# One of four copies of turned probabilities goes to ScalarE, with new orders on VectorE and ScalarE

## The diff under test

VectorE now copies the first halves of three units of a round, and ScalarE the first half of the round's first unit (u, a multiple of four) beside all four second halves. One semaphore for each half becomes three: first halves by VectorE, first halves by ScalarE, second halves. VectorE takes its four mask passes in two pairs with the copies of u-2 and u-1 between them, and turns a finished output block after the fourth mask pass. ScalarE copies the second half of u-2 between the first two exponentials of a round. TensorE's order stays as it is.

```diff
+def dve_moves(units):
+    return units - act_moves(units)
+
+def act_moves(units):
+    return (units + ROUND - 1) // ROUND
...
     # ScalarE, move_pt(u, half)
-                if u in (4, 8):
+                if u in (4, 8) and half == 0:
                     for j in range(GH):
                         act.wait_ge(st_k[u // 4][j], STACKED)
                 slot, s = turned_to(u)
                 nc.scalar.copy(pT[slot][:, TPH * half:TPH * (half + 1), s],
-                               ps_t[T_BANK[u, half]][:, 0].rearrange("p (k n) -> p k n", k=TPH)).then_inc(pt_moved[half], 1)
+                               ps_t[T_BANK[u, half]][:, 0].rearrange("p (k n) -> p k n", k=TPH)
+                               ).then_inc(second_moved if half else first_by_act, 1)
...
     # ScalarE, a round; move(u) is move_pt(u, 1)
                 exponentials(u)
                 if q == 0:
                     copy_v(NT - LATE_V)
+                move(u - 2)
                 exponentials(u + 1)
                 if q == 0:
                     copy_v(NT - 1)
                 if q < WEIGH_FROM:
                     stage_full(EARLY_BLOCKS + q)
-                move(u - 2)
                 move(u - 1)
+                move_pt(u, 0)
                 move(u)
                 exponentials(u + 2)
                 move(u + 1)
                 exponentials(u + 3)
...
     # VectorE, a round; move(u) copies the first half of u
                 masked_max(u)
                 masked_max(u + 1)
+                move(u - 2)
+                move(u - 1)
+                masked_max(u + 2)
+                masked_max(u + 3)
                 n = finished(q)
                 if n is not None:
                     turn_blocks(n)
-                move(u - 2)
-                move(u - 1)
-                masked_max(u + 2)
-                move(u)
-                masked_max(u + 3)
                 move(u + 1)
...
     # TensorE, wait_bank: the half that lay in the bank three turns ago
-                    pe.wait_ge(pt_moved[last[1]], last[0] + 1)
+                    u, half = last
+                    if half:
+                        pe.wait_ge(second_moved, u + 1)
+                    elif u % ROUND:
+                        pe.wait_ge(first_by_dve, dve_moves(u + 1))
+                    else:
+                        pe.wait_ge(first_by_act, act_moves(u + 1))
...
+            def wait_moved(units, half):
+                if half:
+                    pe.wait_ge(second_moved, units)
+                else:
+                    pe.wait_ge(first_by_dve, dve_moves(units))
+                    pe.wait_ge(first_by_act, act_moves(units))
```

More of the change, by code:

```diff
@@ L267, in gnn_layer_kernel @@
         t_done = [sem(f"t_done{i}") for i in range(2)]
-        pt_moved = [sem(f"pt_moved{i}") for i in range(2)]
+        first_by_dve, first_by_act, second_moved = sem("first_by_dve"), sem("first_by_act"), sem("second_moved")
         pv_done = sem("pv_done")
@@ L732, in masked_max, with move_pt @@
                     op0=ALU.add, op1=ALU.min, accum_out=nmax[t // PAIR % 2][:, s, h:h + 1]).then_inc(max_done, 1)
-            def move_pt(u, half):
-                dve.wait_ge(t_done[half], u + 1)
+            def move_pt(u):
+                dve.wait_ge(t_done[0], u + 1)
                 if u >= 2 * GROUP_UNITS:
                     dve.wait_ge(pv_done, u // GROUP_UNITS - 1)
-                if u in (4, 8):
+                if u in (5, 9):
                     for j in range(GH):
@@ L742, in move_pt @@
                 slot, s = turned_to(u)
-                nc.vector.tensor_copy(pT[slot][:, TPH * half:TPH * (half + 1), s],
-                                      ps_t[T_BANK[u, half]][:, 0].rearrange("p (k n) -> p k n", k=TPH)).then_inc(pt_moved[half], 1)
+                nc.vector.tensor_copy(pT[slot][:, 0:TPH, s],
+                                      ps_t[T_BANK[u, 0]][:, 0].rearrange("p (k n) -> p k n", k=TPH)).then_inc(first_by_dve, 1)
             def invert_sums(i):
@@ L793, in move @@
                 if u >= 0:
-                    move_pt(u, 0)
+                    move_pt(u)
             for q in range(ROUNDS):
@@ L936, in turn_probs @@
                 last.then_inc(t_done[half], 1)
+            def wait_moved(units, half):
[4 more added lines that the diff above has]
+                    pe.wait_ge(first_by_act, act_moves(units))
             def weigh_values(n, half):
                 g = n % NG
-                pe.wait_ge(pt_moved[half], GROUP_UNITS * (n + 1))
+                wait_moved(GROUP_UNITS * (n + 1), half)
                 if half == 0:
@@ L960, in weigh_last_values @@
                     if k % TPH == 0:
-                        pe.wait_ge(pt_moved[k // TPH], LAST_UNITS + GH * (s + 1))
+                        wait_moved(LAST_UNITS + GH * (s + 1), k // TPH)
                     for j in range(GH):
```

## The computation

```python
h = maximum(layernorm(x), 0)
q, k, v = heads(h @ Wq + bq), heads(h @ Wk + bk), heads(h @ Wv + bv)
scores = einsum('bhqd,bhkd->bhqk', q, k) / sqrt(32) + beta * adj[:, None]
scores = where(adj[:, None] > 0, scores, -9e15)
out = x + einsum('bhqk,bhkd->bhqd', softmax(scores), v)
```

## The kernel as it stood

| | before |
|---|---|
| time, median of 3 (lowest to highest) | 239.19 us (239.07 to 239.39) |
| the profiled execution: its own time | 240.28 us |
| its span, slowest core (all cores) | 238.5 us (236.1 to 238.5) |
| TensorE matmul busy | 231.0 us (97%) |
| TensorE weight loads busy (overlap the matmuls) | 182.1 us (76%) |
| VectorE busy | 207.7 us (87%) |
| ScalarE busy | 177.3 us (74%) |
| GpSimd busy | 100.1 us (42%) |
| chain that ended last: share of TensorE | 94% |

### One profiled run, no edit

One profiled execution on the slowest core, in us unless ns is written; L12 is line 12 of the kernel. 1 busy time (PEld: TensorE's weight loads), 2 busy tenths in 40 slices (PEclk: granted clock), 3 DMA queues, 4 the chain that ended last, 5 costly groups with the idle time before them and its releaser, 6 DMA issues.

```text
span 238.5 us, 5575 instructions; the slowest of 8 cores (236.1 to 238.5 us)
## 1 busy us (share of the span) xinstructions
PE 231.0 (97%) x2048; PEld 182.1 (76%) x2048; DVE 207.7 (87%) x376; ACT 177.3 (74%) x318; POOL 100.1 (42%) x91
## 2 busy tenths in 40 slices
PE   7799998999999999999999999999999999999994
PEld 7777898988877877778777877778777887778773
DVE  2779983649999999999999999999999999999962
ACT  2267320368998889888988889888898889888870
POOL 2123699973099007859700195793000000505060
PEclk9999999999999999999999999999999999999999
DMA  5994499996330200030249654002230000033011
GB/s 124 271 333 123 106 252 244 244 240 151 75 49 2 91 0 3 2 92 1 96 62 191 152 99 102 16 3 33 36 56 14 1 4 1 13 54 68 5 25 45
DMA packets 32567, 20.73 MB, mean 87 GB/s; under 512 B 24662, under 2 KB 28252, under 8 KB 32540
## 3 DMA queue, kind: packets, MB, share of 16 engines
q1 hardware_dynamic: 30572, 15.13, 28.3%
q0 software_dynamic: 1968, 5.25, 7.9%
HBM read 9.31 MB, written 1.57 MB: 46 GB/s over the span
## 4 chain that ended last, share of the span: by engine, by line
PE 94%; DMA 3%; SPq 1%; issue 1%; DVE 1%; ACT 0%; DVEq 0%
PE ps_t L935 37%; PE ps_s L915 21%; PE ps_o L952 17%; PE ps_s L866 7%; DMA w_raw<-in_L_gnn_Wk 3%; PE ps_o L895 3%; PE ps_t L895 3%; PE ps_o L866 3%; PE ps_s L964 2%; PE ps_s L878 1%; SPq L321 1%; PE ps_t L833 1%; DVE x_res L789 0%; PE ps_o L833 0%; ACT wk L505 0%
## 5 line engine op out<-in xcount | busy, mean ns | idle before, releaser
L565 ACT ACTIVATE prob<-prob,nmax 128x1024 f32<-128x1024 f32 x96 | 109.7, 1149 | 12.0 <-DVE nmax L729 12.0
L729 DVE CUSTOM_DVE_ANT_0 prob<-ps_s,mask 128x1024 f32<-128x1024 f32 x96 | 114.9, 1217 | 1.3
L935 PEld LDWEIGHTS ps_t<-ident,prob 128*128 128x128 f32 x768 | 88.0, 141 | 19.0 <-ACT prob L565 8.6
L935 PE MATMUL ps_t<-ident,prob 128*128 128x128 f32 x768 | 100.6, 274 | 0.0
L577 ACT COPY pT<-ps_t 128x512 f32<-128x512 f32 x96 | 55.5, 581 | 21.9 <-PE ps_t L935 21.9
L743 DVE COPY pT<-ps_t 128x512 f32<-128x512 f32 x96 | 64.0, 686 | 8.5 <-PE ps_t L935 8.2
L915 PE MATMUL ps_s<-ks,qs 96*128 96x512 f32 x192 | 68.7, 439 | 1.0 <-issue 0.9
L952 PE MATMUL ps_o<-pT,v 128*32 128x256 f32 x704 | 42.5, 382 | 0.0
L478 POOL TENSOR_SCALAR mask<-adj_t 128x1024 f32<-128x1024 f32 x6 | 21.9, 3643 | 39.5 <-DVE nmax L729 31.9
L952 PEld LDWEIGHTS ps_o<-pT,v 128*32 128x32 f32 x704 | 20.6, 109 | 19.2 <-DVE pT L743 4.0
L915 PEld LDWEIGHTS ps_s<-ks,qs 96*128 96x128 f32 x192 | 29.0, 190 | 5.6 <-DVE nmax L729 4.3
(11 more groups left out here) (75 smaller groups left out, 163.9 us busy)
## 6 DMA issues: line engine op xcount, KB each, us to landing
ks<-k_stage SPq DMA_DIRECT2D x36, 128.0 KB, 3.9
adj_t<-in_adj POOLq DMA_DIRECT2D x6, 512.0 KB, 3.9
qs<-xb SPq DMA_DIRECT2D x12, 192.0 KB, 3.5
qs<-xb POOLq DMA_DIRECT2D x24, 64.0 KB, 4.0
x_res<-in_x SPq DMA_DIRECT2D x36, 32.0 KB, 2.5
out<-x_res SPq DMA_DIRECT2D x36, 32.0 KB, 1.7
mask<-in_adj SPq DMA_DIRECT2D x2, 512.0 KB, 8.4
xb<-in_x SPq DMA_DIRECT2D x4, 192.0 KB, 4.1
```

The costliest lines, as they stand in the source:

```text
L565: nc.scalar.activation(p[:], p[:], ACT.Exp, bias=nmax[pair % 2][:, s, h:h + 1], scale=-1.0, accum_out=rsum[pair % 2][:, h % GH, h // GH, s ...
L729: nc.vector.tensor_tensor_reduce(out=prob[u % P_SLOTS][:], in0=ps_s[:, b:b + 2, :], in1=mask[t % (2 * PAIR)][:].rearrange("p (a n) -> p a ...
L935: last = nc.tensor.transpose(ps_t[T_BANK[u, half]][:, 0, P * k:P * (k + 1)], prob[u % P_SLOTS][:, cols], ident[:])
```

## Forecast, written ahead of the run

The prediction took TensorE's chain as the bound: removing its wait for VectorE gains 3.8 us at best, ScalarE's new order returns 1 to 2 us, leaving about 2.6 us: 236.6 us, range 235.2 to 239.7 us.

## On the chip

Faster: a run takes 1.3% less time than it did.

The changed kernel takes 236.0 us, median of 4 runs (235.6 to 236.74), against 239.29 us before (239.07 to 239.41): a ratio of 0.9867, 95% interval 0.9841 to 0.9894.

The account below looks back on a forecast made before the run.

Parts of the forecast that it names:

- The bound: TensorE's chain, unbroken through a 7.59 us round: one 0.18 us wait for VectorE, the other 7.41 us its own work.
- The load, not the orders: On VectorE, nearly full: one 0.69 us copy fewer leaves about 6.9 us a round and releases scores before TensorE wants them.
- The gain at best: TensorE's wait for VectorE before the second scores, removed: 0.18 us times some 21 rounds, 3.8 us.
- where ScalarE gives back: ScalarE's copy of u-2 ahead of an exponential and three copies: returns 0.05 to 0.1 us a round, 1 to 2 us.
- ScalarE's work: ScalarE's round: 6.66 us before, about 7.24 with a 0.58 us copy added, fitting under 7.41 with 0.17 to spare.
- The way to the other side: ScalarE's copies release two banks about 0.3 us late each round, exceeding the gain by 0.1 us: about 241.4 us; slower: 0.20.

## Review

### Why the prediction was mostly right, and which step missed

The kernel went from 239.29 to 236.0 us (ratio 0.9867, 0.9841 to 0.9894), because VectorE lost one of its four 0.68 us copies in each round of four units. Its full round had made TensorE, which sets the end, wait 0.20 us a round for freed score slots; the round fell from 7.59 to 7.39 us. The prediction was 236.6 us, in a range of 235.2 to 239.7.

- **The bound: right.** It read TensorE's chain as unbroken, with one true wait a round, and put TensorE's own work at 7.41 us. Measured: 7.39 us. With every copy on both engines cut to half its columns the round was still 7.39 us, so no copy sets it. With only VectorE's copy of each fourth unit cut to a quarter, in the kernel before, the round was 7.38 us and the time fell to 235.26 us: the load of VectorE is the cause, whatever ScalarE does.
- **The load, not the orders: shown.** The prediction named a lighter VectorE as what takes the wait off. With the copy given back to VectorE and the new orders kept, the round was 7.59 us again and the time 239.97 us. With the copy moved and both old orders kept it was 234.59 us.
- **The gain at best: too small.** The prediction took the wait as 0.18 us, in some 21 rounds: 3.8 us. (Steady rounds are the 20 from the first multiplication by the values to the last round; the three rounds ahead of them hold a late projection in its place.) With the copy moved and both old orders kept, the gain was 4.60 us (239.19 to 234.59), and 4.69 by the chain. About 4.1 of it is 0.20 us in each of the 20 steady rounds. Another 0.39 is a wait of the same kind in the first round: from the transposes behind its late projection to the next projection the chain took 3.08 us (50.37 to 53.45) in the kernel before, 3.09 with the copy given back to VectorE, and 2.69 (49.98 to 52.67) in the changed one. The other two rounds with a late projection gave 0.05 and 0.11 us (7.64 to 7.59 and 7.53). The sum had one wait of one size in each round and left these out.
- **The step that missed: where ScalarE gives back.** The prediction let ScalarE's copies hold TensorE up by 0.05 to 0.1 us in every round, 1 to 2 us in all. In the 20 steady rounds it was zero: 147.80 us with the new order of ScalarE, 147.73 with both old orders. All of it came in three rounds that the prediction did not look at: 0.28 and 0.34 us in the two early rounds with a late projection, where ScalarE also stages that projection (0.58 us of the chain), and 0.32 us in the last round. Together 0.94 us, near the low end of the forecast, but this is luck: the sum was reached by a delay in 20 rounds that have none.
- **Why those three rounds: ScalarE's new order.** It copies the second half of u-2 between two exponentials, for which it must wait for TensorE, and so the exponential and all copies behind it start later. With only that order put back, the three rounds took 7.59, 7.53 and 6.45 us instead of 7.87, 7.87 and 6.77, and the time was 234.6 us, beside 235.36 us for the changed kernel. With the order kept and the copy given back to VectorE they took 7.88, 7.87 and 6.78 us, so it is the order and not the extra copy. VectorE's new order is worth nothing measurable.
- **ScalarE's work: sized too high.** The prediction put it at 6.66 + 0.58 = 7.24 us a round. ScalarE idled 6.5 us in 20 rounds, so it worked 7.39 - 0.33 = 7.06 us. Part of the gap is that a copy behind another adds only (1.55 - 0.59) / 2 = 0.48 us; the rest stays open.
- **The way to the other side: did not happen in the steady rounds, but it was near.** It needed copies that free two banks 0.3 us late in every round. In the last round TensorE has no scores to make ahead of the transposes that want these banks, so it wants them some 0.47 us sooner (the chain's share of a pair of scores) and is held 0.32 us. By these two numbers the copies have an estimated 0.15 us to spare in a steady round.

By the chain, counted from those first transposes on, the change gave -4.07 - 0.39 + 0.46 + 0.32 = -3.68 us, the 0.46 being 0.23 us in each of the two early rounds against the kernel before (7.64 to 7.87). The two measurements of the changed kernel lie around it: 3.29 us under the kernel before, and 3.9 us when measured again (235.4 us, beside 239.3 for the kernel before). The forecast of 2.6 us was low by 1.1 us against the chain. About 0.9 of this is the gain at best (3.8 for 4.7); the rest is ScalarE's give-back, 1.2 us in the middle of the forecast where 0.94 was due.

### What to carry to other kernels

A wait of the bounding engine that repeats each round, taken times the rounds, is what relieving its partner can give in the steady part: here 0.20 us x 20, though 0.68 us a round was moved. The engine that takes the work cost nothing here as long as its round stayed shorter than the bounding one and its results came before they were wanted, with an estimated 0.15 us to spare. So look for slack in the rounds that are not like the rest (with extra work for the receiver, or with less work for the bound engine), since a reordering that is free in the steady round can cost there; and waits hide there too, which the sum over steady rounds leaves out (0.39 us here). When a change moves work and reorders it, test each alone: here the move was the gain, 4.6 us, and ScalarE's reordering a loss of 0.94 us by the chain and 0.76 us by the times.

### What the runs showed of the hardware

- A copy from PSUM took 686, 418 and 285 ns on VectorE for 512, 256 and 128 columns (128 partitions, float32), about 1.04 ns a column and 150 ns beside; on ScalarE 593 and 370 ns for 512 and 256 columns, about 0.87 ns a column. Behind one another ScalarE's copies came 0.48 us apart. The Trainium skill, "ScalarE: Activation LUTs", section "What ACT_TABLE_LOAD costs", has 186 ns + 0.833 ns a column for an ACTIVATE with immediate scale and bias and an overlap of about 93 ns between neighbours, which by the page would be an estimate of 613 and 399 ns, and 0.52 us apart. The trace is 20 to 40 ns below, and the measurement decides.
- TensorE loads no weights for 0.36 us before and for 0.41 us after the 32 matmuls with the values, in the steady rounds of every kernel run here. The list of waits names VectorE, ScalarE or "issue" for it by turns, but it did not change with all copies halved, so no copy releases it. These matmuls use 128x32 weights between others of 128x128 and 96x128. In the early rounds of the changed kernel, where a projection with 128x128 weights stands in their place, the loads follow within 0.06 us on both sides. The Trainium skill, "TensorEngine Tiling (Array Packing)", section "Key Properties", says that changing the tiling mode drains TensorE; the two gaps agree with that, but no run here changed the shape of these weights alone, so it is not shown. The gaps are not lost time of their length. The chain counts the scores ahead of the values 0.47 us, as elsewhere in the round, and the twelve transposes behind the values 1.46 us, where twelve behind a projection take 1.32 us: about 0.14 us a round.
